# Expert slots: the six input projections in three pairs at every second step, and B u three steps later

### What does this kernel compute?

```python
proj = h @ W_in                                   # 4096 x 256 @ 256 x 768
data, gate = proj[..., :384], proj[..., 384:]
u = silu(conv3(data))
Bu = einsum('bti,si->tbs', u, Bm)                 # 16 states
states = scan(s -> s @ M + Bu_t)
out = (sigmoid(gate) * (states @ Cm.T)) @ W_out
...
w = softmax over the chosen experts               # 4096 x 16
q, k, v = (einsum('ne,neh->nh', w, einsum('nc,ech->neh', x, p)) for p in (q_proj, k_proj, v_proj))
attn = softmax(q @ k.T / sqrt(128)); o = attn @ v
out = einsum('enh,ehc->nc', einsum('ne,nh->enh', w, o), o_proj)
```

### Which lines change?

The six projections stood after steps 31 to 36, one in each. Now two stand after step 32, two after step 34 and two after step 36. The input term B u stood after step 49 and now stands after step 52, right behind the transposes of Q and K of tile 2.

```diff
-        PE_TRANSPOSE_N2, PE_Y, PE_OUT, PE_PROJECT, PE_TRANSPOSE_H2, PE_LOGITS, PE_BU = 20, 24, 27, 31, 40, 44, 49
+        PE_TRANSPOSE_N2, PE_Y, PE_OUT, PE_PROJECT, PE_TRANSPOSE_H2, PE_LOGITS, PE_BU = 20, 24, 27, 32, 40, 44, 52
...
                         if ahead >= 2:
                             if r == PE_TRANSPOSE_N2:
                                 n2_transposes(*a)
-                            if PE_PROJECT <= r < PE_PROJECT + 2 * FI:
+                            if PE_PROJECT <= r < PE_PROJECT + 2 * FI and (r - PE_PROJECT) % 2 == 0:
                                 project(r - PE_PROJECT, *a)
+                                project(r - PE_PROJECT + 1, *a)
                             if r == PE_BU:
                                 input_term(*a)
```

### Where does the old version spend its time?

How to read it: one execution, slowest core, us unless ns; L and a number is a source line. 1 busy time by engine, 2 the same in 40 slices (tenths; PEclk the granted TensorE clock), 3 DMA queues, 4 the chain that set the end, 5 groups by cost and what they waited for, 6 DMA issues and landing times. The chain is left out here.

```text
span 1399.0 us, 21090 instructions
## 1 busy us (share of the span) xinstructions
PE 1361.3 (97%) x6974; PEld 1204.5 (86%) x6974; DVE 1153.9 (82%) x2176; ACT 685.4 (49%) x1350; POOL 725.8 (52%) x641
## 2 busy tenths in 40 slices
PE   7989999999999999999999899999999999999997
PEld 5889999999999999999999777878787878788776
DVE  7886886868868778585778898989898989999866
ACT  4702314013121040320101598888888888888983
POOL 1551412214113140140123477888888888888897
PEclk9999999999999999999999999999999999999999
DMA  8201110111111101001147500000001010010000
GB/s 230 82 16 32 40 28 28 40 32 29 28 38 29 33 23 43 30 26 28 57 144 230 206 2 19 12 31 16 31 16 31 9 39 8 16 31 16 15 9 31
DMA packets 83389, 63.01 MB, mean 45 GB/s; under 512 B 14240, under 2 KB 76112, under 8 KB 83024
## 3 DMA queue, kind: packets, MB, share of 16 engines
q1 hardware_dynamic: 55136, 46.00, 10.5%
q10 hardware_dynamic: 28144, 15.67, 3.8%
HBM read 36.55 MB, written 25.03 MB: 44 GB/s over the span
## 5 line engine op out<-in xcount | busy, mean ns | idle before, releaser
L1793 PE MATMUL ps<-w_hi,memory_r 128*128 128x384 f32 x2048 | 561.2, 341 | 2.3 <-POOL w_lo L728 1.8
L1481 DVE SCALAR_TENSOR_TENSOR wst<-ps,w_cur,wst 128x384 f32<-128x384 f32 x480 | 295.2, 615 | 150.8 <-PE ps L1793 134.3
L2014 POOL TENSOR_TENSOR memory_rest<-memory_rest,pf 128x512 f32<-128x512 f32 x248 | 346.6, 1398 | 65.9 <-ACT pf L2121 57.2
L1793 PEld LDWEIGHTS ps<-w_hi,memory_r 128*128 128x128 f32 x2048 | 373.8, 188 | 6.9 <-issue 4.1
L1793 PE MATMUL ps<-w_lo,memory_r 128*128 128x384 f32 x1024 | 343.4, 335 | 0.0
L2187 DVE TENSOR_TENSOR p_lo<-pf,p_hi 128x512 fp32r<-128x512 f32 x256 | 281.8, 1101 | 33.1 <-ACT p_hi L2123 32.1
L1793 PEld LDWEIGHTS ps<-w_lo,memory_r 128*128 128x128 f32 x1024 | 192.6, 188 | 4.7 <-issue 1.4
L2121 ACT ACTIVATE pf<-ps 128x512 f32<-128x512 f32 x256 | 153.1, 598 | 72.3 <-PE ps L2293 54.3
L2081 ACT COPY ps<-shift_rows 128x512 f32<-128x512 f32 x254 | 151.7, 597 | 5.8
L2123 ACT ACTIVATE p_hi<-ps 128x512 fp32r<-128x512 f32 x256 | 152.0, 594 | 0.0
L2168 DVE TENSOR_REDUCE mx<-ps 128x1 f32<-128x512 f32 x224 | 147.7, 679 | 1.2 <-PE ps L2282 1.2
(11 more groups left out here) (256 smaller groups left out, 2198.6 us busy)
## 6 DMA issues: line engine op xcount, KB each, us to landing
qk_scratch<-wst ACTq DMA_DIRECT2D x56, 128.0 KB, 2.2
x_scratch<-memory SPq DMA_DIRECT2D x8, 512.0 KB, 2.9
o_scratch<-memory_rest SPq DMA_DIRECT2D x16, 256.0 KB, 3.2
x2b<-x_scratch SPq DMA_DIRECT2D x32, 128.0 KB, 2.2
out_x<-memory_rest SPq DMA_DIRECT2D x32, 128.0 KB, 1.7
v_scratch<-wst ACTq DMA_DIRECT2D x60, 64.0 KB, 1.8
memory<-in_x SPq DMA_DIRECT2D x7, 512.0 KB, 4.1
memory_r<-qk_scratch SPq DMA_DIRECT2D x9, 256.0 KB, 4.4
```

Source lines behind the costliest of these rows:

```text
L1481: nc.vector.scalar_tensor_tensor(out=dst, in0=src, scalar=w, in1=dst, op0=ALU.mult, op1=ALU.add).then_inc(moe_acc, 1)
L1793: ins = nc.tensor.matmul(ps[:, s % MOE_BANKS, 0:H3], x_part[p][:, k, rows], w_part[:, k, e].rearrange("p t h -> p (t h)"), start=(k == 0 a ...
L2014: nc.gpsimd.tensor_tensor(p_sum[:, p], p_sum[:, p], pf[:, j % PB], ALU.add).then_inc(p_summed, 1)
```

### How fast was the old version?

| what | value |
|---|---|
| median of 3 runs | 1403.19 us (1401.58 to 1404.46) |
| profiled execution, own time | 1400.98 us |
| its span in the trace | 1399.0 us |
| TensorE matmul busy | 1361.3 us, 97% of the span |
| VectorE busy | 1153.9 us, 82% |
| ScalarE busy | 685.4 us, 49% |
| GpSimd busy | 725.8 us, 52% |
| TensorE granted clock | 0.998 |

### What did the forecast say?

The prediction took TensorE to bound the expert stage, without idle time. Waits of +7.4 us less 1.2 us given back made +6.2 us, forecast as 1409.2 us, range 1405.5 to 1412.5 us.

### Did it help?

New time over old: 1.0067, so slower.

| | before | after |
|---|---|---|
| median | 1401.24 us (6 runs, 1400.84 to 1404.46) | 1411.49 us (6 runs, 1408.96 to 1415.77) |
| ratio | | 1.0067, 95% interval 1.0056 to 1.0077 |
| span of the profiled execution | 1399.0 us | 1408.2 us |
| VectorE busy | 1153.9 us | 1153.3 us |
| idle of TensorE before the expert products (w_hi) | 2.3 us | 10.1 us |

The kernel became slower by 0.67%, which is 9.4 us; the two medians alone lie 10.25 us apart. (The median of before is now over six executions; the three known ahead of the prediction gave 1403.19 us.) The work is the same; TensorE has 7.8 us more idle time before the expert products.

What follows compares the result with a forecast made beforehand.

Steps and rivals of the forecast that it cites:

- Nothing that is merely reordered can gain much: Expert stage: TensorE's matmuls show no idle time in 400 us, so reordering can save only the seams between groups.
- the pairs of projections give no wait: Projections in expert steps: VectorE gets slack, the third evacuation ends before step 35's convolution; no wait, next to no gain.
- VectorE's lag doesn't depend on TensorE: Behind step 46 VectorE falls behind whatever TensorE does, so the wait stands in each slot with B u.
- step 53 finds its bank free: Behind step 52, B u gives VectorE 2.8 us, so the next step has no wait.
- Step 52 waits for step 48's accumulation, 1.24 us: With B u moved away, steps 50 and 51 end at 430.0; TensorE then waits until 431.24, 1.24 us.
- Six slots have this wait: The 1.24 us wait before step 52 was counted in each of six slots with B u, +7.4 us.
- 0.2 us a slot are given back at the seams: The gap of about 0.1 us before B u and seams between formats: 0.2 us a slot, -1.2 us.
- The sum, +6.2 us: Over the whole kernel: +7.4 us of waits in six slots and -1.2 us given back, +6.2 us.
- the seams alone: Rival: VectorE's slow operations stand elsewhere or move, no wait arises, about 1401.5 us; no chance of its own given.

### Why was the prediction right, and which of its terms were mis-sized?

**The main cause: B u had covered a lag of VectorE, and moving it three steps later uncovered it.** B u, the mixer's input term, is a group of six TensorE matmuls that has nothing to do with the expert products around it. In the expert slots TensorE never idled before the change, and a product may start only when VectorE's accumulation four steps back is done. VectorE falls behind at steps 46 to 48, since small operations of the routing stand still until GpSimd's large ones end. Before, B u stood after step 49 and kept TensorE busy for 2.8 us meanwhile. After, TensorE came to step 52 too early and waited 1.3 us for the accumulation of step 48, in five slots: 6.4 us, and 1.4 us more in the first slot. With B u alone moved to step 52 the kernel took 1413.04 us, 1.0074 of the kernel before, with the same waits to a tenth of a us. With B u after step 51, in front of the product that waited, it took 1401.04 us and the waits were gone. With B u left at step 52 and VectorE's routing one step later it took 1401.71 us (ratio 0.9997), again without the wait of step 52. So it is the meeting of the two, not the place of either.

Point by point:

- *Nothing that is merely reordered can gain much, since TensorE has no idle time; the pairs of projections give no wait.* It held: with the pairs alone, 1401.62 us, ratio 0.9991 (0.9981 to 1.0000), no wait of an expert product; a slot was 0.12 us shorter.
- *VectorE's lag doesn't depend on TensorE, and step 53 finds its bank free.* Both held. From the accumulation of step 46 to that of step 48 VectorE took 5.77 us after and 5.75 us before, and behind step 52 no product waits in those five slots.
- *Step 52 waits for step 48's accumulation, 1.24 us.* It held in the step and the releaser, but the cost was put too low. The 1.24 us was how late the product would start. The profile's 1.26 to 1.29 us in each of five slots looks the same, but is another quantity: it runs from the end of the product in front, and products start 0.17 us apart while each record is 0.34 us long. The product started 1.60 us behind the one in front instead of 0.17 us, so 1.43 us late, and the one behind it came 0.28 us later instead of 0.17 us: 1.54 us together. The lengths of the slots say the same: 90.23 us with the routing one step later, 91.79 us with the whole change, 1.56 us for the wait. Of the 0.19 us between 1.24 and 1.43, 0.12 us is that steps 50 and 51 were taken to begin where B u had begun, at 427.92, and not at 427.80, where the next product would have been due; 0.05 us lies between the end of the accumulation and the start of the product, and 0.02 us is VectorE's lag.
- *Six slots have this wait.* Five have it. The first slot has a wait of 0.43 us at the step that answers to it, since VectorE's first slow operation is 1.68 us long in it, not 2.27 us, and a wait of 1.00 us that the prediction didn't have. ScalarE copies B u before Q and K of tile 2; with a later B u this copy is late, VectorE waits 1.95 us for it, and TensorE for VectorE.
- *0.2 us a slot are given back at the seams.* More was: a slot takes 90.58 us before, 90.45 us with the pairs alone, and 90.23 us with B u after step 52 as well but without the wait (VectorE's routing a step later), 0.34 us less in all. The six matmuls of B u take 2.74 us there and not 2.84 us.
- *The sum, +6.2 us, came out too low; the profiled executions differ by 9.2 us.* The sum has 1.04 us for each of six slots. By the starts of the transposes of each block's last tile, the five slots lost 1.2 us each, 6.0 us together, and the first one 1.9 us: the expert stage became 7.9 us longer. The start in front of it was 0.2 us shorter, and the last 1.5 us lie behind the stage.
- *The forecast of 1409.2 us and its range.* That 1411.49 us lies within 1405.5 to 1412.5 us is in part luck. The forecast stood on the first three executions of before, 1403.19 us; with all six the median is 1401.24 us, and the same shift and range from there would have ended at 1410.55 us, below it. The mechanism was right and its size too small. From 1403.19 us the sum gives 1409.4 us and the seams alone 1402.0 us, not 1409.2 and 1401.5 us; nothing hangs on these tenths.

The last 1.5 us, in the windows at the start of the attention stage (stretch, then busy time and count of TensorE, its weight loads, VectorE, ScalarE and GpSimd, then TensorE's granted clock as a share of full speed, DMA share, GB/s). The kernel before, after, and the kernel with the pairs alone:

```profile
785.00:790.00 5.00, 3.59 (x15) 2.26 (x13) 2.30 (x2) 4.55 (x9) 2.09 (x3) 1.00 1.04 304
```

```profile
790.00:795.00 5.00, 3.65 (x12) 2.75 (x10) 1.99 (x6) 1.09 (x2) 0.87 (x2) 0.66 0.43 128
```

```profile
785.00:790.00 5.00, 3.61 (x9) 2.40 (x8) 1.26 (x2) 3.61 (x7) 1.39 (x2) 0.50 1.13 323
```

TensorE has waits of 0.7, 0.35, 1.4 and 1.4 us at the hand-over in all three. In the profiled execution of before the clock stayed at the full level, 2.4 GHz, through them; after, it fell for some us (0.66 as a mean of the 5 us), and with the pairs alone it stood at 0.50, 1.2 GHz, for the whole window. The stretch from the last tile's transpose to the second block of scores took 6.65 us (781.07 to 787.72) in the first, 7.87 us (788.79 to 796.66) in the second and 8.37 us (780.39 to 788.76) in the third. It goes with neither part of the change: it took 8.37 us too with B u alone moved and with B u after step 51, and 6.65 us, at the full clock, with the whole change and the routing one step later. Two of these kernels are not slower than before by their medians (1401.62 and 1401.04 us, against 1402.43 us). So it is read here as scatter; each kernel has one trace, and these don't tell what decides it.

That VectorE stands still behind GpSimd is read from the traces; no run moved GpSimd's operations. The subtraction with two inputs in on-chip memory (SBUF) takes 2.27 us beside GpSimd and 0.22 us without it, the single-source maximum 1.87 us and 0.18 us, and each ends within 0.1 us behind GpSimd's instruction. The accumulations beside them, which read one of their two arrays from the matmul banks (PSUM), keep their 0.6 us. The Trainium skill, SBUF — State Buffer, "Who interferes with whom", states that a VectorE instruction with two SBUF inputs contends with a GpSimd instruction that reads SBUF, that one with at most one SBUF input outside the 2-port modes doesn't, and that against a 2-port one whoever issues first blocks the other for its whole instruction. The trace agrees for the subtraction and the accumulations; for the maximum it shows that it was held, and not in which mode it ran.

### What carries over to other kernels?

On an engine without idle time, ask of each group not only what it does but what it hides: the group that is moved away may be the one under which a slower engine catches up. Compare the time at which a buffer comes free with the time at which it would be wanted; this gives the step at which the loss appears, and here the loss was all or nothing within one step (1401.04 us with B u after step 51, 1411.49 us after step 52). Price a wait by how much later the next products start, and not by the idle time in the row alone. If a place is wanted for its own sake, the lag can be moved instead: here, starting the small VectorE operations a step later, when GpSimd's large one was nearer its end, cost nothing (1401.71 us) and shortened the first of them.

### What did the runs show of the hardware?

- A VectorE subtraction on 64 columns grows from 0.22 us to 2.3 us when it meets a GpSimd operation of 4.4 us; in the kernel that started it a step later it takes 1.23 us, and in the first slot 1.68 us. It ends within 0.1 us behind GpSimd's operation each time.
- A wait of TensorE that the trace gives as 1.26 us cost 1.56 us in the length of the slot, from 90.23 us to 91.79 us.
- Around waits of 0.35 to 1.4 us at the hand-over between two stages, TensorE's granted clock fell to 0.50 in four of six profiled kernels and stayed at 1.00 in two, worth up to 8.37 - 6.65 = 1.7 us.
